# Layer 1's rope kept in its projection's PSUM bank, with the high part rounded on ScalarE

## The chip, the cores and the metric

One Trainium2 chip, all 8 of its cores; each core computes 256 of the 2 x 1024 tokens' rows (every fourth group of 32) of the last stages and shares nothing with the others while it runs. The metric is the device time in microseconds of the slowest core. Engines: PE is TensorE, ACT is ScalarE, DVE is VectorE, POOL is GpSimd, SP is SyncE, whose queue issues the transfers.

## The reference, cut to what matters

Four blocks follow one another on x (2 x 1024 x 256), each with a layer norm ahead and a residual: attention, a ternary feed-forward block, a second attention ("layer 1") and a block of experts. The change lies in layer 1:

```python
q = (h @ Wq).reshape(N, S, 32, 64).transpose(0, 2, 1, 3)     # 32 query heads
k = (h @ Wk).reshape(N, S, 8, 64).transpose(0, 2, 1, 3)      # 8 key groups, 4 heads each
v = (h @ Wv).reshape(N, S, 8, 64).transpose(0, 2, 1, 3)
q, k = _rope(q), _rope(k)                # x * cos + rot(x) * sin, rot swaps neighbours (one negated)
scores = (q @ k.T + alibi) / 8           # per head
scores = 30 * tanh(scores / 30)
probs = softmax(where(causal, scores, -inf))
out = (probs @ v) @ Wo + bo
```

The matmuls of the projections and of the scores take their operands in two parts, high (rounded to fp32r) and low (the rest), so that a product is a sum of two or three matmuls.

## The kernel before, in words

`layer1_attention` runs after the ternary block. Its loop goes over 8 groups g and, in each, over 6 chunks of key blocks, (0), (1), (2), (3), (4, 5), (6, 7): 48 steps s = 6 g + c, in 50 rounds. The own 256 queries of 4 heads are the columns; since the mask is causal, block kb needs 256 - 32 kb of the queries, so chunks get narrower.

What each engine does in round s, in the order of its own queue:

- **TensorE**: scores(s + 2) into one of two slots of PSUM (it waits until tanh(s), the last reader of that slot, is done), mix(s - 2) (probabilities times values, after the masks of that step), then the items of the round.
- **ScalarE**: tanh(s + 1) from PSUM, then exp(s). In rounds 36 to 43 it also rounds weights of the expert block.
- **GpSimd**: the causal masks of step s, one per block, then the sine product of the items of the round.
- **VectorE**: `add_up(s - 2)`, which adds the probabilities of the step's blocks onto block 0 (for the denominators), then `split` of the items of round s - 1, then the items of round s: `rotate` for a q or k, `normalise` for a denominator, `add_output` for an output projection.

The **items** are the small TensorE jobs that stand between the scores: ("k", pair, half) and ("q", g) projections, ("den", g), the denominators, and ("wo", g), the output projection. Four items of the front (k(0, 0), q(0), k(0, 1), q(1)) run ahead of the loop, among the value projections. Then k(1, 0) stands in round 1, k(1, 1) in 5, q(2) in 4; q(3), k(2, 0) in 10, 11; from there a q in round 6 m + 4, a k in 6 m + 5, wo in 6 m + 1 and den in 6 m + 3. The last q, q(7), stands in round 34, the last k in 29. Items take two PSUM banks, 6 and 7, in turn: item n waits until the bank of item n - 2 is given back (`freed`).

**Rope** of an item, before: VectorE's `rotate` reads the bank twice, a shuffle that swaps neighbours into `swapped` (L1402) and the product with cos into `straight` (L1404). After these two the bank is free. GpSimd multiplies `swapped` by sin (`turn_sines`, L1317). One round later `split` on VectorE adds the two in SBUF (L1415), rounds the sum into the high part (L1430) and subtracts that from it for the low part (L1432). SyncE's queue, in its own order (`place_queries`, `place_keys`), moves the parts to the tiles `queries`, `keys_hh` and `keys_la`, from which the scores' matmuls read; for k(0, 0) and q(0) ScalarE copies what stays in its own partitions (`copy_keys`, `copy_queries`). Before the scores can start, q(0) and k(0, 0) must be moved.

Of the kernel before, what the change touches and what calls it, by code (L numbers as in the profile page):

```python
# [11 lines left out]
P = 128  # L12
# [1049 lines left out]
def layer1_attention(nc, rows, next_rows, own, ident, psum, arena, queries, keys_hh, keys_la, wv_parts, wk_parts, wq_parts, wo1, bias, aux, scales, out_bank,  # L1062
# [15 lines left out]
    with ExitStack() as ctx:  # L1078
# [14 lines left out]
        straight, swapped = sb("straight", [P, 2, 512]), sb("swapped", [P, 2, 512])  # L1093
# [70 lines left out]
        SIN_LAG, SPLIT_LAG = 0, 1  # L1164
# [111 lines left out]

        with nc.Block() as block:
# [65 lines left out]
            def _(act):  # L1343
# [20 lines left out]
                for t in range(TT):  # L1364
# [5 lines left out]
                    if t == TT // 2:  # L1370
                        copy_keys(act)
                    if t == TT // 2 + 1:
                        copy_queries(act)
                    if t == TT - 1:
                        tanh(0)
                    act.wait_ge(value_filled, t + 1)
                    nc.scalar.activation(values[:, t, :], psum[:, VALUE_BANK(t), :], ACT.Copy).then_inc(values_done, 1)
                for s in range(ROUNDS):
                    if s + 1 < STEPS:
                        tanh(s + 1)  # L1380
# [12 lines left out]
            def _(dve):  # L1393
                def rotate(it):
# [3 lines left out]
                    if r >= 2:  # L1398

                        dve.wait_ge(split_done, r - 1)  # L1400
# [3 lines left out]
                    nc.vector.tensor_tensor(table_view(it, straight[:, r % 2, :]), table_view(it, bank),  # L1404
                                            table(it, cos_sb), ALU.mult).then_inc(rotated, 1)

                def split(it):

                    r, kind = nth_rope[it], it[0]
                    mine = [i for i in ropes if i[0] == kind]  # L1410
                    before = mine.index(it)

                    dve.wait_ge(roped, r + 1)
                    dve.wait_ge(rotated, 2 * r + 2)
                    nc.vector.tensor_tensor(straight[:, r % 2, :], straight[:, r % 2, :], swapped[:, r % 2, :],  # L1415
                                            ALU.add).then_inc(summed, 1)
                    dve.wait_ge(summed, r + 1)

                    if kind == "q" and it[1] >= 2:
                        last = it[1] - 1 if it[1] > 2 else 0  # L1420
                        dve.wait_ge(queries_in[last % 2], queries_moved(last))
                        if last == 0:
                            dve.wait_ge(placed, PLACED)
                    elif kind == "k" and before >= 2:
                        _, pair, half = mine[before - 1] if before > 2 else mine[0]
                        dve.wait_ge(keys_in[half], keys_moved(pair, half))
                        if before == 2:
                            dve.wait_ge(placed, KEYS_PLACED)
# [91 lines left out]
                for s in range(ROUNDS):  # L1520
                    if LAG <= s < LATE_STEP + LAG:
                        add_up(s - LAG)
                    for it in step_items[s - SPLIT_LAG] if s >= SPLIT_LAG else []:
                        if it in nth_rope:
                            split(it)
# [550 lines left out]
```

## Time and profile before

| what | us |
|---|---|
| median of 3 runs (403.72 to 406.25) | 405.49 |
| span of the profiled execution, slowest core (core 3) | 402.5 |
| spans of the 8 cores | 393.2 to 402.5 |
| PE busy | 373.4 (93%) |
| DVE busy | 289.4 (72%) |
| ACT busy | 217.0 (54%) |
| POOL busy | 140.7 (35%) |

The span runs from the first to the last instruction of the core that took longest; the page shows no other time for that execution. Shares are means over stages with different limits. Layer 1's attention takes about the stretch from 231 to 386 us of the span, its rounds that from 255 on. A busy PE is a row of matmuls that are pipelined, so "93%" doesn't say that it is at its peak; the waits say what it waited for.

### The profile page before, as it was taken

The numbers are of one execution on the slowest core, as the hardware profiler recorded it, in microseconds if no ns is written. First come the engines' busy times: TensorE is split into PE (matmuls) and PEld (weight loads), VectorE is DVE, ScalarE is ACT, GpSimd is POOL, SyncE is SP. The second block draws the span as 40 slices with busy tenths as digits, with TensorE's granted clock in tenths as the row PEclk, the third lists the DMA queues.
The fourth block names the chain that finished last, engine by engine and source line by source line (L and its number), as shares of the span: only waits on it lengthen the run. The fifth ranks groups of instructions, "written<-read, shape, count | busy, mean of one in ns | idle before, by whom it ended". The sixth has DMA issues, their size and how long they took to land. (4 is left out here: it accounts for less than half of the span.)

```text
span 402.5 us, 7251 instructions; the slowest of 8 cores (393.2 to 402.5 us)
## 1 busy us (share of the span) xinstructions
PE 373.4 (93%) x2688; PEld 237.4 (59%) x2688; DVE 289.4 (72%) x489; ACT 217.0 (54%) x369; POOL 140.7 (35%) x136
## 2 busy tenths in 40 slices
PE   8989998999999999998999797597999999999986
PEld 8744556335445445456787575454657556556585
DVE  2556997558788785226747689269999999996863
ACT  1231352456776777872665565387455556487421
POOL 0037006999000000000565013067356464595300
PEclk9998998569999999999999999899999999999999
DMA  7775322320440000000940074633273743630010
GB/s 138 224 205 126 70 42 49 66 48 4 79 81 5 2 2 3 2 2 0 344 182 2 0 182 111 166 78 96 66 167 89 221 116 90 167 86 26 25 54 26
DMA packets 21742, 34.63 MB, mean 86 GB/s; under 512 B 5128, under 2 KB 12296, under 8 KB 21580
## 3 DMA queue, kind: packets, MB, share of 16 engines
q1 hardware_dynamic: 20524, 32.59, 31.8%
q0 software_dynamic: 768, 1.18, 1.4%
q10 hardware_dynamic: 416, 0.40, 0.5%
q8 instruction: 22, 0.36, 0.4%
q14 instruction: 12, 0.10, 0.1%
HBM read 14.96 MB, written 0.72 MB: 39 GB/s over the span
## 5 line engine op out<-in xcount | busy, mean ns | idle before, releaser
L669 ACT ACTIVATE a_probs<-psum 128x512 f32<-128x512 f32 (+2 forms) x160 | 79.0, 563 | 45.8 <-PE psum L738 23.6
L563 DVE TENSOR_REDUCE a_part_max<-psum 128x2 f32<-128x1024 f32 (+2 forms) x80 | 86.2, 1114 | 23.2 <-PE psum L738 15.0
L1361 ACT ACTIVATE arena<-psum 128x896 f32<-128x896 f32 (+4 forms) x48 | 38.9, 810 | 47.4 <-PE psum L1630 46.8
L1327 POOL TENSOR_TENSOR arena<-arena,keep_sb 128x128 f32<-128x128 f32 x64 | 49.9, 796 | 29.1 <-ACT arena L1383 29.1
L1451 DVE TENSOR_TENSOR arena<-arena 128x896 f32<-128x896 f32 (+6 forms) x52 | 48.5, 933 | 3.5 <-PE psum L1651 1.2
L730 PE MATMUL psum<-a_q,a_k 50*128 50x512 f32 (+3 forms) x192 | 41.1, 443 | 2.8 <-DMA a_q<-a_max_low 1.0
L831 PE MATMUL psum<-a_probs,a_values 128*17 128x512 f32 (+3 forms) x384 | 43.5, 529 | 0.0
L1629 PE MATMUL psum<-queries,keys_hh 128*128 128x512 f32 (+4 forms) x96 | 36.9, 389 | 6.3 <-DMA queries<-a_q_low 5.4
L1651 PE MATMUL psum<-arena,a_values 128*64 128x512 f32 (+7 forms) x256 | 41.1, 424 | 1.1 <-POOL arena L1327 1.0
L730 PE MATMUL psum<-a_k,a_q 48*128 48x512 f32 (+3 forms) x192 | 38.8, 433 | 3.0 <-DMA a_k<-a_kl 2.1
L1383 ACT ACTIVATE arena<-arena 128x896 f32<-128x896 f32 (+4 forms) x48 | 40.2, 840 | 0.0
L1317 POOL TENSOR_TENSOR a_swapped<-a_swapped,sin 128x512 f32<-128x512 f32 x16 | 20.5, 1285 | 55.8 <-DVE a_swapped L1402 55.8
L730 PEld LDWEIGHTS psum<-a_q,a_k 50*128 50x128 f32 x192 | 19.9, 194 | 33.9 <-ACT a_probs L669 31.4
L2003 POOL CAST keys_hh<-arena 112x1024 fp32r<-112x1024 f32 x1 | 1.0, 1038 | 95.3 <-DMA arena<-key_aux 95.3
L1629 PEld LDWEIGHTS psum<-queries,keys_hh 128*128 128x128 f32 x96 | 18.5, 193 | 24.1 <-issue 19.8
L1630 PE MATMUL psum<-queries,keys_la 128*128 128x512 f32 (+4 forms) x96 | 32.5, 348 | 0.0
L730 PEld LDWEIGHTS psum<-a_k,a_q 48*128 48x128 f32 x192 | 20.0, 200 | 14.5 <-issue 9.2
L839 PE MATMUL psum<-a_ones 128*128 128x128 f32 x156 | 25.5, 310 | 1.0 <-DVE a_ones L622 1.0
L839 PEld LDWEIGHTS psum<-a_ones 128*128 128x128 f32 x156 | 21.6, 213 | 3.3 <-issue 1.6
L1651 PEld LDWEIGHTS psum<-arena,a_values 128*64 128x64 f32 x256 | 13.7, 135 | 14.7 <-issue 8.1
L1018 PE MATMUL psum<-xh,queries 128*128 128x512 f32 x48 | 19.2, 400 | 1.9 <-PEq L464 1.2
L1630 PEld LDWEIGHTS psum<-queries,keys_la 128*128 128x128 f32 x96 | 18.7, 194 | 1.5
(193 smaller groups left out, 685.2 us busy)
## 6 DMA issues: line engine op xcount, KB each, us to landing
keys_hh<-a_k_high SPq DMA_DIRECT2D x26, 128.0 KB, 2.3
queries<-a_q_high SPq DMA_DIRECT2D x26, 128.0 KB, 2.4
a_raw<-w SPq DMA_DIRECT2D x3, 768.0 KB, 10.4
arena<-wq SPq DMA_DIRECT2D x1, 2048.0 KB, 12.4
a_wo<-wo SPq DMA_DIRECT2D x8, 256.0 KB, 3.9
queries<-a_q_low SPq DMA_DIRECT2D x13, 128.0 KB, 2.4
keys_la<-a_k_low SPq DMA_DIRECT2D x12, 128.0 KB, 2.4
rows<-x SPq DMA_DIRECT2D x4, 256.0 KB, 7.8
```

The costliest lines, as they stand in the source:

```text
L563: nc.vector.reduce_max(part_max[:, u % 2, s, :, pair:pair + per, qb], scores, AXIS.X).then_inc(free, 1)
L669: nc.scalar.activation(to[:, pair:pair + per, par, :], score_bank(c, par, per * (512 - q0)).rearrange("k (b n) -> k b n", b=per), ACT.Exp, ...
L730: last = nc.tensor.matmul(to[par], first, second, start=True, stop=mask is None)
L831: last = nc.tensor.matmul(psum[32 * h:32 * h + HD0 + 1, OUT, q0:512], values[:, kb, QUAD * UNITS[u][0] + h, :], probs[:, g % GROUP_SLOTS, ...
L839: nc.tensor.matmul(psum[:, bank, 0:P], ones[:, :], ones[:, :], start=True, stop=True)
L1327: nc.gpsimd.tensor_tensor(part, part, keep[:, :].unsqueeze(1).broadcast_to([P, REP, OB]), ALU.mult).then_inc(masks_done, 1)
L1361: nc.scalar.activation(to, scores, ACT.Tanh, scale=1.0 / (30.0 * HD1 ** 0.5)).then_inc(tanhs_done, 1)
L1383: nc.scalar.activation(chunk(s), chunk(s), ACT.Exp, scale=30.0).then_inc(exps_done, 1)
L1451: nc.vector.tensor_tensor(to, to, of, ALU.add).then_inc(adds_done, 1)
L1629: nc.tensor.matmul(to, hh[:, cols], mine[:, 0], start=True, stop=False)
L1630: last = nc.tensor.matmul(to, la[:, cols], mine[:, 1], start=False, stop=True)
L1651: last = nc.tensor.matmul(out[:, :, OB * kb:OWN], values[:, kb, HD1 * g:HD1 * g + HD1], prob(s, kb)[:, :, a, :], start=(kb == 0), stop=(kb ...
```

## The change

Rope stays in the bank. `rotate` writes the product with cos back into the bank, in place, behind a wait for the shuffle. `split` is taken apart. `sum_parts`, on VectorE one round after `rotate` (SUM_LAG = 1), adds `swapped` onto the bank in place. `high_part`, on ScalarE two rounds after (HIGH_LAG = 2), rounds the bank into the high part; it stands ahead of the round's tanh and takes over the waits for the tile's earlier transfers. `low_part`, on VectorE two rounds after (LOW_LAG = 2), subtracts the high part from the bank. The tile `straight` goes. The bank is given back after the low part. In the front, TensorE's values 4, 5 and 6 are put between the four items.

```diff
@@ -1090,7 +1090,7 @@
         HOME = [slice(HD1 * a, HD1 * a + HD1) for a in range(2)]
         AWAY = HOME[::-1]
         probs = [arena[:, at_block[NB] * n:at_block[NB] * (n + 1)] for n in range(2)]
-        straight, swapped = sb("straight", [P, 2, 512]), sb("swapped", [P, 2, 512])
+        swapped = sb("swapped", [P, 2, 512])
         high = {kind: sb(f"{kind}_high", [P, 512], FP32R) for kind in "qk"}
         low = {kind: sb(f"{kind}_low", [P, 512], FP32R) for kind in "qk"}
@@ -1161,7 +1161,7 @@
         LAG = 2
-        SIN_LAG, SPLIT_LAG = 0, 1
+        SIN_LAG, SUM_LAG, HIGH_LAG, LOW_LAG = 0, 1, 2, 2
         FIRST = [("k", 0, 0), ("q", 0), ("k", 0, 1), ("q", 1)]
         ROUNDS = STEPS + LAG
         step_items = [[] for _ in range(ROUNDS)]
@@ -1273,6 +1273,25 @@
                 nc.scalar.activation(queries[0][HOME[0], part, :, 0, :], hi[HOME[0], :, :], ACT.Copy).then_inc(placed, 1)
             act.wait_ge(split_done, r + 1)
             nc.scalar.activation(queries[0][HOME[1], 0, :, 1, :], lo[HOME[1], :, :], ACT.Copy).then_inc(placed, 1)
+
+        def high_part(act, it):
+
+            r, kind = nth_rope[it], it[0]
+            mine = [i for i in ropes if i[0] == kind]
+            before = mine.index(it)
+
+            if kind == "q" and it[1] >= 2:
+                last = it[1] - 1 if it[1] > 2 else 0
+                act.wait_ge(queries_in[last % 2], queries_moved(last))
+                if last == 0:
+                    act.wait_ge(placed, PLACED)
+            elif kind == "k" and before >= 2:
+                _, pair, half = mine[before - 1] if before > 2 else mine[0]
+                act.wait_ge(keys_in[half], keys_moved(pair, half))
+                if before == 2:
+                    act.wait_ge(placed, KEYS_PLACED)
+            act.wait_ge(summed, r + 1)
+            nc.scalar.activation(parts_of(it)[0].bitcast(FP32R), psum[:, item_bank(number[it]), :], ACT.Copy).then_inc(high_done, 1)
         with nc.Block() as block:
             @block.sync
@@ -1368,14 +1387,21 @@
                         act.wait_ge(rows["std_ready"], 2)
                         nc.scalar.activation(table_loaded[:, :], rows["std"][:, 0:1], ACT.Tanh)
                     if t == TT // 2:
+                        high_part(act, FIRST[0])
                         copy_keys(act)
                     if t == TT // 2 + 1:
+                        high_part(act, FIRST[1])
                         copy_queries(act)
+                        high_part(act, FIRST[2])
                     if t == TT - 1:
+                        high_part(act, FIRST[3])
                         tanh(0)
                     act.wait_ge(value_filled, t + 1)
                     nc.scalar.activation(values[:, t, :], psum[:, VALUE_BANK(t), :], ACT.Copy).then_inc(values_done, 1)
                 for s in range(ROUNDS):
+                    for it in step_items[s - HIGH_LAG] if s >= HIGH_LAG else []:
+                        if it in nth_rope:
+                            high_part(act, it)
                     if s + 1 < STEPS:
                         tanh(s + 1)
                     if s < STEPS:
@@ -1397,39 +1423,28 @@
                     dve.wait_ge(item_filled, n + 1)
                     if r >= 2:
-                        dve.wait_ge(split_done, r - 1)
+                        dve.wait_ge(summed, r - 1)
                     bank = psum[:, item_bank(n), :]
                     nc.vector.stream_shuffle(swapped[:, r % 2, :], bank, [i ^ 1 for i in range(32)])\
                         .then_inc(rotated, 1)
-                    nc.vector.tensor_tensor(table_view(it, straight[:, r % 2, :]), table_view(it, bank),
+                    dve.wait_ge(rotated, 2 * r + 1)
+                    nc.vector.tensor_tensor(table_view(it, bank), table_view(it, bank),
                                             table(it, cos_sb), ALU.mult).then_inc(rotated, 1)
-                def split(it):
-
-                    r, kind = nth_rope[it], it[0]
-                    mine = [i for i in ropes if i[0] == kind]
-                    before = mine.index(it)
-
+                def sum_parts(it):
+
+                    r = nth_rope[it]
+                    bank = psum[:, item_bank(number[it]), :]
                     dve.wait_ge(roped, r + 1)
                     dve.wait_ge(rotated, 2 * r + 2)
-                    nc.vector.tensor_tensor(straight[:, r % 2, :], straight[:, r % 2, :], swapped[:, r % 2, :],
-                                            ALU.add).then_inc(summed, 1)
-                    dve.wait_ge(summed, r + 1)
-
-                    if kind == "q" and it[1] >= 2:
-                        last = it[1] - 1 if it[1] > 2 else 0
-                        dve.wait_ge(queries_in[last % 2], queries_moved(last))
-                        if last == 0:
-                            dve.wait_ge(placed, PLACED)
-                    elif kind == "k" and before >= 2:
-                        _, pair, half = mine[before - 1] if before > 2 else mine[0]
-                        dve.wait_ge(keys_in[half], keys_moved(pair, half))
-                        if before == 2:
-                            dve.wait_ge(placed, KEYS_PLACED)
+                    nc.vector.tensor_tensor(bank, bank, swapped[:, r % 2, :], ALU.add).then_inc(summed, 1)
+
+                def low_part(it):
+
+                    r = nth_rope[it]
                     hi, lo = parts_of(it)
-                    nc.vector.tensor_copy(hi.bitcast(FP32R), straight[:, r % 2, :]).then_inc(high_done, 1)
                     dve.wait_ge(high_done, r + 1)
-                    nc.vector.tensor_tensor(lo.bitcast(FP32R), straight[:, r % 2, :], hi.bitcast(FP32),
+                    nc.vector.tensor_tensor(lo.bitcast(FP32R), psum[:, item_bank(number[it]), :], hi.bitcast(FP32),
                                             ALU.subtract).then_inc(split_done, 1)
                 def add_up(s):
@@ -1505,13 +1520,17 @@
                 normalise_rows(nc, dve, rows, 1, xn)
                 rotate(k0)
                 low_rows(nc, dve, rows, 1, NORM_BANKS)
-                split(k0)
+                sum_parts(k0)
                 rotate(q0)
-                split(q0)
+                low_part(k0)
+                sum_parts(q0)
+                low_part(q0)
                 rotate(k1)
+                sum_parts(k1)
                 rotate(q1)
-                split(k1)
-                split(q1)
+                low_part(k1)
+                sum_parts(q1)
+                low_part(q1)
                 nc.vector.memset(ones[:, :], 1.0).then_inc(setup, 1)
                 dve.wait_ge(taken, 16 * TT)
@@ -1520,9 +1539,12 @@
                 for s in range(ROUNDS):
                     if LAG <= s < LATE_STEP + LAG:
                         add_up(s - LAG)
-                    for it in step_items[s - SPLIT_LAG] if s >= SPLIT_LAG else []:
+                    for it in step_items[s - LOW_LAG] if s >= LOW_LAG else []:
                         if it in nth_rope:
-                            split(it)
+                            low_part(it)
+                    for it in step_items[s - SUM_LAG] if s >= SUM_LAG else []:
+                        if it in nth_rope:
+                            sum_parts(it)
                     for it in step_items[s]:
                         if it in nth_rope:
                             rotate(it)
@@ -1595,7 +1617,7 @@
                     it = ITEMS[n]
                     if it in nth_rope:
-                        return rotated, 2 * nth_rope[it] + 2
+                        return split_done, nth_rope[it] + 1
                     if it[0] == "den":
                         return recip_done, RECIP_STEPS * it[1] + 1
                     return wo_added, it[1] + 1
@@ -1670,10 +1692,11 @@
                 pe.wait_ge(rows["high_ready"], 2)
                 item(q0)
+                value(TT // 2)
                 item(k1)
+                value(TT // 2 + 1)
                 item(q1)
-                for t in range(TT // 2, TT - 1):
-                    value(t)
+                value(TT // 2 + 2)
                 pe.wait_ge(values_done, TT // 2)
```

## Rows read from the trace of the kernel before

**Rows 1.** Waits of PE, 255 to 365 us: total, times, longest

```profile
PE psum L1629 <- DMA queries<-a_q_low: 5.4, 1, 5.4
PE psum L1581 <- DVE arena L1451: 3.1, 5, 1.3
PE psum L1651 <- POOL arena L1327: 1.0, 1, 1.0
```

**Rows 2.** Timeline of PE: start, us, engine, line, what [idle before]

```profile
289.61 0.34 PE L1629 MATMUL psum<-queries,keys_hh 128*128 128x384 f32 x1
...
291.31 0.41 PE L1629 MATMUL psum<-queries,keys_hh 128*128 128x320 f32 x1
...
292.58 1.99 PE L1590 MATMUL psum<-a_wo,a_context 128*128 128x256 f32 x8
294.22 0.58 PE L1629 MATMUL psum<-queries,keys_hh 128*128 128x512 f32 x1
...
298.32 1.08 PE L1581 MATMUL psum<-arena,a_ones 128*64 128x512 f32 x4 [0.42 <-DVE arena L1451]
...
302.77 0.37 PE L1629 MATMUL psum<-queries,keys_hh 128*128 128x448 f32 x1
```

**Rows 3.** Timeline of DVE over the same period

```profile
286.71 0.74 DVE L1402 STREAM_SHUFFLE a_swapped<-psum 128x512 f32<-128x512 f32 x1
...
287.94 1.56 DVE L1451 TENSOR_TENSOR arena<-arena 128x640 f32<-128x640 f32 x1
289.43 0.95 DVE L1415 TENSOR_TENSOR a_straight<-a_straight,a_swapped 128x512 f32<-128x512 f32 x1
290.41 0.56 DVE L1430 CAST a_q_high<-a_straight 128x512 fp32r<-128x512 f32 x1
...
292.85 2.14 DVE L1451 TENSOR_TENSOR arena<-arena 128x512 f32<-128x512 f32 x2
...
303.02 0.73 DVE L1402 STREAM_SHUFFLE a_swapped<-psum 128x512 f32<-128x512 f32 x1
```

**Rows 4.** Timeline of ACT over the same period: tanh(13) and tanh(14)

```profile
287.53 0.92 ACT L1361 ACTIVATE arena<-psum 128x896 f32<-128x896 f32 x1 [1.82 <-PE psum L1630]
...
290.51 0.81 ACT L1361 ACTIVATE arena<-psum 128x768 f32<-128x768 f32 x1 [1.11 <-PE psum L1630]
```

**Rows 5.** Timeline of POOL over the same period

```profile
287.53 1.29 POOL L1317 TENSOR_TENSOR a_swapped<-a_swapped,sin 128x512 f32<-128x512 f32 x1 [5.33 <-DVE a_swapped L1402]
288.78 1.91 POOL L1327 TENSOR_TENSOR arena<-arena,keep_sb 128x128 f32<-128x128 f32 x2
292.43 1.27 POOL L1317 TENSOR_TENSOR a_swapped<-a_swapped,sin 128x512 f32<-128x512 f32 x1 [1.75 <-DVE a_swapped L1402]
```

**Rows 6.** Timeline of all engines in the ternary block

```profile
193.71 0.70 DVE L951 TENSOR_TENSOR psum<-psum,f_gate 128x512 f32<-128x512 f32 x1 [0.41 <-ACT f_gate L987]
...
194.44 0.60 ACT L997 ACTIVATE f_hidden_h<-psum 128x512 fp32r<-128x512 f32 x1 [0.77 <-DVE psum L951]
```

**Rows 7.** Timeline of all engines, rounds 2 to 4

```profile
265.47 0.93 DVE L1415 TENSOR_TENSOR a_straight<-a_straight,a_swapped 128x512 f32<-128x512 f32 x1 [0.83 <-POOL a_swapped L1317]
...
266.56 0.50 PE L1629 MATMUL psum<-queries,keys_hh 128*128 128x512 f32 x1
...
270.24 0.74 DVE L1402 STREAM_SHUFFLE a_swapped<-psum 128x512 f32<-128x512 f32 x1
```

**Rows 8.** Timeline of all engines, rounds 35 to 37

```profile
351.69 0.37 PE L1629 MATMUL psum<-queries,keys_hh 128*128 128x448 f32 x1
...
355.11 0.41 PE L1629 MATMUL psum<-queries,keys_hh 128*128 128x320 f32 x1
```

**Rows 9.** The tile a_q_low, 231 to 262 us: its transfer

```profile
L1256 SPq DMA_DIRECT2D queries<-a_q_low x1: 591/591/591, 246.9 to 246.9; - x1
...
DMA to landing us min/median/max: 7.7/7.7/7.7
```

**Rows 10.** The tile a_k_high, 231 to 262 us: its two transfers

```profile
DMA to landing us min/median/max: 2.8/6.7/10.6
```

## The prediction

> **What bounds the kernel now.** I read the waits of TensorE first, over the 110 us in which layer 1's attention runs. The reader is to see how little it waits: once the scores have begun, 3.1 us for VectorE's adds and 1.0 us for a mask, and before them a single gap of 5.4 us for one transfer [rows 1]. So a gain here is worth at most those 4.1 us, unless the gap ahead of the scores moves.
>
> The timelines of one period come next: steps 10 to 15, with q(3) projected in round 10, k(2, 0) in round 11, wo(0) in 13 and den(1) in 15. TensorE goes from item to item with one wait of 0.42 us, at den, for VectorE [rows 2]. VectorE goes from q's shuffle at 286.71 to the next one at 303.02, a period of 16.31 us, nearly without a pause [rows 3]. ScalarE is the one with time: it waits 1.82 us ahead of tanh(13) and 1.11 us ahead of tanh(14) [rows 4]. The change gives work of the full engine to the one that has time, so it looks like a gain. What decides is where in ScalarE's queue the new instruction stands and for whom it waits.
>
> **The change part by part.** The sum is made against the profiled execution: its span is 402.5 us on the slowest core. The median of the runs is 405.49, so 3.0 us lie around the span or between executions; they are added unchanged.
>
> *VectorE loses* the cast of the high part, 0.56 us [rows 3], for each of 16 projections, and the sum gets shorter: 0.95 us from two SBUF operands beside a busy GpSimd [rows 3] against 0.70 for a product in place in a PSUM bank with one SBUF operand, which is the same form [rows 6]. Product with cos, sum and low part I all take at that 0.70. It gains a wait between shuffle and product: today an instruction without a wait begins some 0.07 before its predecessor ends (the add ends at 287.94 + 1.56 = 289.50, the sum begins at 289.43), one with a wait 0.03 after (289.43 + 0.95 = 290.38, the cast at 290.41) [rows 3]. That is 0.1 us.
>
> *ScalarE gains* one 128x512 copy out of PSUM per projection, 0.60 us, 0.03 us after VectorE's instruction that releases it (193.71 + 0.70 = 194.41, start at 194.44) [rows 6]. It stands in its round s ahead of tanh(s + 1), for the item of round s - 2. Round 12 therefore reads: high(q), tanh(13), exp(12); round 13: high(k), tanh(14), exp(13). Both rows of tanh show ScalarE already waiting there for scores that TensorE makes directly behind the projection; from now on it waits instead for VectorE's sum, which in VectorE's queue stands behind add_up. Behind the waiting ScalarE stand tanh(13) and tanh(14), and scores(15) and scores(16) on TensorE wait for these two, since the scores have two slots in PSUM. exp(12) comes later too, but mix(12) needs it only behind scores(16). The waits for the parts' earlier transfers move to ScalarE with the copy; those transfers left a period, 16 us, before, and hold nobody.
>
> *The period, walked through.* q: shuffle 286.71 to 287.45, product 287.49 to 288.19. The 640-wide add of round 11 ended at 289.50, beside GpSimd's sine product, which began 0.08 after the shuffle and ended at 288.82 [rows 3, 5]; the sine keeps its place, so I let the add end at 289.50 though it starts 0.18 later. Sum 289.43 to 290.13. ScalarE: high part 290.16 to 290.76, tanh(13) with its 0.92 [rows 4] to 291.68. scores(15) stood at 291.31 [rows 2], so TensorE is held 0.37.
>
> k: shuffle 290.06 to 290.80 (its projection was over at 289.61 [rows 2]), product 290.84 to 291.54. Its sine product begins at 290.88, as GpSimd's masks end at 288.78 + 1.91 = 290.69, and takes 1.27, to 292.15 [rows 5]. The two adds of round 12 ended at 292.85 + 2.14 = 294.99 [rows 3], 1.29 after the sine product's end at 293.70 [rows 5]; now they end at 292.15 + 1.29 = 293.44. Low part of q 293.37 to 294.07, sum of k 294.00 to 294.70, high part of k 294.73 to 295.33, tanh(14) with its 0.81 [rows 4] to 296.14. scores(16) stood at 294.22 [rows 2]: held 1.92.
>
> On TensorE, wo now waits for the low part of q, since the bank is given back later: 294.07 + 1.64 (292.58 to 294.22 [rows 2]) = 295.71. That is hidden behind tanh(14), by 0.43. From scores(16) to the next q's end TensorE needs 302.77 - 294.22 = 8.55, less the 0.42 at den [rows 2], which go: den comes at about 299.8, and the two adds that it needs stand right behind the sum that ended at 294.70. So the period grows by 1.92 - 0.42 = 1.50, to 17.81.
>
> *How often.* Four periods have both q and k (rounds 10, 16, 22, 28): 4 x 1.50 = 6.0. Ahead of them k(1, 0) of round 1: its sum began at 265.47, behind its sine product [rows 7]; with 0.70 it ends at 266.17, high part 266.20 to 266.80, tanh(4), as wide as tanh(13), to 267.72, and scores(6) stood at 266.56 [rows 7]: 1.16. The period of q(2) and k(1, 1) lasted 286.71 - 270.24 = 16.47 [rows 3, 7] and becomes 17.81: 1.34. Behind them q(7) alone (round 34): tanh(37) ends 291.68 - 286.71 = 4.97 after q's shuffle, which comes 0.25 after the projection (302.77 to 303.02 [rows 2, 3]); the projection ended at 351.69 and scores(39) stood at 355.11 [rows 8], so 356.91 - 355.11 = 1.80. Together 6.0 + 1.16 + 1.34 + 1.80 = 10.3 us.
>
> *The front.* k(0, 1) and q(1) now wait for the low parts of k(0, 0) and q(0), and the values are put between them as cover. What starts the scores is q(0)'s low transfer: issued at 246.9, it landed 7.7 us later, at 254.6 [rows 9], and of k(0, 0)'s two high transfers ahead of it in the same queue one took 10.6 us and the other 2.8 [rows 10]. A backlog of the queue sets that landing, not the issue. ScalarE's copies and the hand-over delay q(0)'s parts by some 0.6 to 1 us; cost between 0 (behind the backlog) and 1.0 (if it counts in full). I take 0, by rows 9 and 10. If TensorE ends its projections 1 us later, the gap of 5.4 us covers it [rows 1]. The parts' DMAs in the rounds leave with the same sums, within 1 us of today, for a use a period later: 0.
>
> *Bounds of the adds,* the term that no row shows in its new place. Below: no delay by GpSimd, at the 0.70 per 512 of rows 6, so 0.88 for the 640 and 1.23 for the pair. Then q's sum ends at 289.63, k's shuffle waits for its projection (289.61 + 0.25), the pair ends at 292.50, tanh(14) at 295.20: held 0.98, period + 0.56, in all 4 x 0.56 + 1.16 + 0.40 + 1.30 = 5.1. Above: the durations of today in full, pair to 293.79, period + 1.85, in all 12.2; with the front's 1.0, 13.2. I take the walk, since the sine products that hold the adds remain.
>
> **The rivals.** *VectorE's relief counts, ScalarE is not held.* For: VectorE has no idle time in the period and loses over 0.7 us at each projection; TensorE's waits for it would go, 3.1 + 1.0 [rows 1]: 402.5 - 4.1, or 401.4 by the median. It decides if k's sum ends by 294.22 - 0.81 - 0.63 = 292.78; the walk has 294.70, and even the unhindered adds 293.76. The Trainium skill, VectorE: DVE Perf Modes, Rules for kernel authors, says to "Minimize op *count*, not sems", and here one operation of five leaves VectorE; by that rule alone this rival would be the result.
>
> *The bank is held too long.* If ScalarE gets through, wo still waits for q's low part: 295.71 against 294.22, less 0.42, 1.07 in each of four periods, 4.3 in all: 409.8. Against it: it lies 0.43 behind the other hold. The Trainium skill, PSUM — Partial Sum Buffer, Summary: rules for kernel authors, says to evacuate promptly; keeping rope in the bank does the reverse, from 288.19 to 294.07, and this is the time that its rule gives.
>
> *It evens out.* If the held rounds only eat slack that TensorE's dense rows hide, it stays within 1% of 405.5. Against it: rows 2 show one wait in 16 us, so there is no slack to eat.
>
> **How the numbers follow.** A measurement of this kernel can tell about 1% (4 us) from no change. ScalarE held, 10.3 us longer, its own range 5.1 to 13.2: 0.71. Bank alone, 409.8: 0.07. Evens out: 0.09. VectorE's relief, 401.4: 0.13. Time: 405.5 + 10.3 = 415.8. The range reaches below the bank case and up to 418.7, which leaves out the relief and part of the even case. Faster 0.13, same 0.09, slower 0.78.
>
> **What would show it.** In the changed profile: ScalarE's wait for VectorE's sum ahead of its new copy, some 2 to 3 us twice a period; TensorE's waits ahead of scores(15) and scores(16) for tanh, 0.37 and 0.43, with 1.1 at wo for the low part between them (1.92 together); no wait at den; a period of 17.8. The sum on VectorE at 0.70 in every place. The first scores as late after the first projection as now. I would be wrong if the adds of rounds 11 and 12 got so short that k's sum ended before 292.8 on this clock, or if a full VectorE let TensorE run on through shorter periods.

## The result and the profile after

The changed kernel took 421.47 us in the median (419.95 to 424.71) against 404.61 for the kernel before, run beside it: a ratio of 1.0413, with an interval of 1.0319 to 1.0508. Measured once more later (below), it was 417.14 against 405.39, 1.0334 (1.0277 to 1.0392). It is slower, as forecast; the first median lies above the top of the range (418.7), the second inside it. Ratios, and medians over the cores of several runs, are taken from the runs in the faster of the chip's two states alone.

From the page of the profiled execution (core 6): its first line, the busy times, and the granted clock in 40 slices of the span:

```profile
span 418.1 us, 7251 instructions; the slowest of 8 cores (406.3 to 418.1 us)
PE 381.8 (91%) x2688; PEld 242.2 (58%) x2688; DVE 276.5 (66%) x473; ACT 223.3 (53%) x385; POOL 127.2 (30%) x136
PEclk9988997579999999999999997996999989999999
```

VectorE has 12.9 us less to do than before, GpSimd 13.5 less, ScalarE 6.3 more. The engine that was relieved was not what the end waits for. TensorE's waits from 256 to 380 us, the view of [rows 1] (total, times, longest), and ScalarE's under them:

```profile
PE psum L1651 <- ACT arena L1380: 8.2, 9, 3.2
PE psum L1651 <- DMA queries<-a_q_low: 5.0, 1, 5.0
PE psum L1612 <- DVE a_q_low L1447: 4.6, 4, 1.2
ACT a_q_high L1294 <- DVE psum L1440: 26.5, 6, 4.5
ACT a_k_high L1294 <- DVE psum L1440: 12.6, 6, 2.2
```

TensorE no longer waits for the adds (3.1 us) or for a mask (1.0). It waits 8.2 us for tanh and 4.6 for the low part ahead of wo. ScalarE stands 39 us ahead of its new copy; that is not all lost, but tanh stands behind it.

One period with a q and a k, on the three engines. TensorE, as in [rows 2]:

```profile
317.06 0.42 PE L1651 MATMUL psum<-queries,keys_hh 128*128 128x320 f32 x1 [0.28 <-ACT arena L1380]
...
319.55 1.99 PE L1612 MATMUL psum<-a_wo,a_context 128*128 128x256 f32 x8 [1.15 <-DVE a_q_low L1447]
321.55 0.50 PE L1651 MATMUL psum<-queries,keys_hh 128*128 128x512 f32 x1
...
322.56 1.08 PE L1673 MATMUL psum<-arena,a_values 128*64 128x512 f32 x4
...
324.97 1.03 PE L1603 MATMUL psum<-arena,a_ones 128*64 128x512 f32 x4
```

VectorE, as in [rows 3]:

```profile
312.12 0.73 DVE L1428 STREAM_SHUFFLE a_swapped<-psum 128x512 f32<-128x512 f32 x1
312.89 0.70 DVE L1431 TENSOR_TENSOR psum<-psum,cos 128x512 f32<-128x512 f32 x1
313.50 1.40 DVE L1466 TENSOR_TENSOR arena<-arena 128x640 f32<-128x640 f32 x1
314.82 0.68 DVE L1440 TENSOR_TENSOR psum<-psum,a_swapped 128x512 f32<-128x512 f32 x1
...
316.80 2.10 DVE L1466 TENSOR_TENSOR arena<-arena 128x512 f32<-128x512 f32 x2
318.82 0.68 DVE L1447 TENSOR_TENSOR a_q_low<-psum,a_q_high 128x512 fp32r<-128x512 f32 x1
319.42 0.68 DVE L1440 TENSOR_TENSOR psum<-psum,a_swapped 128x512 f32<-128x512 f32 x1
...
329.60 0.74 DVE L1428 STREAM_SHUFFLE a_swapped<-psum 128x512 f32<-128x512 f32 x1
```

ScalarE, as in [rows 4]:

```profile
315.60 0.60 ACT L1294 ACTIVATE a_q_high<-psum 128x512 fp32r<-128x512 f32 x1 [4.46 <-DVE psum L1440]
316.10 0.91 ACT L1380 ACTIVATE arena<-psum 128x896 f32<-128x896 f32 x1
...
320.20 0.60 ACT L1294 ACTIVATE a_k_high<-psum 128x512 fp32r<-128x512 f32 x1 [2.25 <-DVE psum L1440]
320.69 0.81 ACT L1380 ACTIVATE arena<-psum 128x768 f32<-128x768 f32 x1
```

The chain reads backwards: scores(16) behind tanh(14), that behind k's high copy, that behind k's sum on VectorE (it ends at 320.10), and that behind the two adds and q's low part. From shuffle to shuffle the period is 17.48 us, before it was 16.31.

In the period of q(2) there is no wo, and the whole hold stands in one place. TensorE, and then the windows (length; busy time of PE, PEld, DVE, ACT, POOL; then PEclk, DMA share, GB/s):

```profile
283.84 0.79 PE L1651 MATMUL psum<-queries,keys_hh 128*128 128x512 f32 x1 [3.15 <-ACT arena L1380]
...
285.63 1.98 PE L1673 MATMUL psum<-arena,a_values 128*64 128x512 f32 x4
280.00:283.00 3.00, 0.69 (x10) 0.42 (x8) 2.79 (x6) 0.75 (x3) 0.46 (x1) 0.99 0.69 165
283.00:289.00 6.00, 5.16 (x14) 2.68 (x16) 1.96 (x3) 4.69 (x8) 1.36 (x3) 0.50 0.77 182
289.00:292.00 3.00, 3.00 (x12) 1.05 (x8) 0.93 (x2) 1.02 (x2) 0.87 (x2) 0.87 0.02 3
```

While TensorE stood still for 3.15 us its granted clock fell to 0.50, the lower level (1.2 of 2.4 GHz), and the four matmuls of mix took 1.98 us. In the period shown above the same form took 1.08. Later in the same core (338 to 341 us) the clock fell once more, with holds of 0.28 and 1.16 ahead of it:

```profile
337.04 3.29 PE L1612 MATMUL psum<-a_wo,a_context 128*128 128x256 f32 x8 [1.16 <-DVE a_q_low L1447]
338.00:341.00 3.00, 3.00 (x9) 2.36 (x8) 1.62 (x3) 3.00 (x5) 0.45 (x1) 0.50 0.70 167
```

Measures per core serve all the comparisons below, since the slowest core alone mixes in when it started. The rows e1 to e9 are the experiments of the next section. The first column is when scores(0) began, over the 8 cores; the second how long it was from there to the core's end (its span less the first column), median of 8; then the time from q(2)'s shuffle to q(3)'s and from q(3)'s to q(4)'s, medians of 8; then the measured ratio.

| kernel | scores(0) at | to the end | q(2) to q(3) | q(3) to q(4) | ratio |
|---|---|---|---|---|---|
| before | 245.1 to 254.9 | 148.05 | 16.47 | 16.31 | 1 |
| changed | 245.6 to 256.3 | 159.65 | 19.06 | 17.53 | 1.0413 |
| changed, again | 245.6 to 254.4 | 159.4 | 19.06 | 17.53 | 1.0334 |
| e1_high_later | 245.6 to 255.0 | 149.95 | 15.26 | 17.10 | 1.0084 |
| e2_in_sbuf | 245.5 to 254.3 | 162.9 | 19.76 | 17.85 | 1.0363 |
| e3_all_on_vector | 244.3 to 253.3 | 143.7 | 15.78 | 15.81 | 0.9926 |
| e5_warm | 245.4 to 253.6 | 156.75 | 17.50 | 17.53 | 1.0235 |
| e6_low_first | 243.0 to 254.6 | 143.65 | 15.03 | 15.62 | 0.9906 |
| e7_sum_first | 244.5 to 256.1 | 161.75 | 15.88 | 19.7 | 1.0356 |
| e8_warm_all | 244.3 to 255.2 | 156.8 | 17.50 | 17.54 | 1.0305 |
| e9_low_first_warm | 245.3 to 256.1 | 141.6 | 14.67 | 15.62 | 0.9848 |

With the stretch ahead of scores(0), which grew by 0.4 (23.56 to 23.93 us from the first projection on), a core is 12.0 us longer. The 15.6 us between the two profiled spans are a start later by 1.4 (256.3 against 254.9) and 14.2 from there on: core 6 is one of three that lost most to the clock (161.4 to 161.8 us from scores(0) on, the other five 159.2 to 159.7).

### The profile page after: what moved, and what is told of

Same layout as the page of the kernel before. It is cut to its first block and busy times, and to the rows that moved or that the text cites. A ratio compares the mean times of both kernels' runs of the same rounds, so it can differ in the third digit from the quotient of the medians.

```text
span 418.1 us, 7251 instructions; the slowest of 8 cores (406.3 to 418.1 us)
## 1 busy us (share of the span) xinstructions
PE 381.8 (91%) x2688; PEld 242.2 (58%) x2688; DVE 276.5 (66%) x473; ACT 223.3 (53%) x385; POOL 127.2 (30%) x136
## 5 line engine op out<-in xcount | busy, mean ns | idle before, releaser
L1346 POOL TENSOR_TENSOR arena<-arena,keep_sb 128x128 f32<-128x128 f32 x64 | 36.8, 586 | 61.9 <-ACT arena L1409 61.7
L1466 DVE TENSOR_TENSOR arena<-arena 128x896 f32<-128x896 f32 (+6 forms) x52 | 45.8, 880 | 14.3 <-PE psum L1673 12.3
L1651 PE MATMUL psum<-queries,keys_hh 128*128 128x512 f32 (+4 forms) x96 | 38.0, 400 | 13.3 <-ACT arena L1380 8.2
L1380 ACT ACTIVATE arena<-psum 128x896 f32<-128x896 f32 (+4 forms) x48 | 39.0, 812 | 14.2 <-PE psum L1652 14.1
L1673 PE MATMUL psum<-arena,a_values 128*64 128x512 f32 (+7 forms) x256 | 42.5, 436 | 0.1
L1651 PEld LDWEIGHTS psum<-queries,keys_hh 128*128 128x128 f32 x96 | 19.4, 202 | 33.8 <-issue 17.0
L1652 PE MATMUL psum<-queries,keys_la 128*128 128x512 f32 (+4 forms) x96 | 33.6, 360 | 0.0
L730 PEld LDWEIGHTS psum<-a_k,a_q 48*128 48x128 f32 x192 | 20.2, 201 | 13.9 <-issue 8.7
L1612 PE MATMUL psum<-a_wo,a_context 128*128 128x256 f32 x64 | 17.0, 415 | 4.6 <-DVE a_q_low L1447 4.6
```

Of the source, the lines that this page charges most:

```text
L730: last = nc.tensor.matmul(to[par], first, second, start=True, stop=mask is None)
L1346: nc.gpsimd.tensor_tensor(part, part, keep[:, :].unsqueeze(1).broadcast_to([P, REP, OB]), ALU.mult).then_inc(masks_done, 1)
L1380: nc.scalar.activation(to, scores, ACT.Tanh, scale=1.0 / (30.0 * HD1 ** 0.5)).then_inc(tanhs_done, 1)
L1466: nc.vector.tensor_tensor(to, to, of, ALU.add).then_inc(adds_done, 1)
L1651: nc.tensor.matmul(to, hh[:, cols], mine[:, 0], start=True, stop=False)
L1652: last = nc.tensor.matmul(to, la[:, cols], mine[:, 1], start=False, stop=True)
```

## The experiments

**The rounding copy one round later.** In the changed kernel, one number:

```diff
-        SIN_LAG, SUM_LAG, HIGH_LAG, LOW_LAG = 0, 1, 2, 2
+        SIN_LAG, SUM_LAG, HIGH_LAG, LOW_LAG = 0, 1, 3, 2
```

> HIGH_LAG = 3 in the changed kernel: ScalarE's rounding copy stands one round later in its queue, behind tanh(13) and exp(12), and nothing else moves. Theory 1 (ScalarE, waiting for VectorE's sum, holds tanh, and the holds let the clock fall): the holds at scores(6), (9), (10), (15), (39) go, no cold stretch after the first period; wo's wait for the low part stays, about 1.45 us in each of four periods, period about 17.35 against 17.5; 410 to 413 us against 421.5 of the changed kernel. Theory 2 (the bank given back late is what costs): about 420 to 422, as that wait is untouched. Theory 3 (the in-place PSUM forms are slow): 420 to 422.

408.17 us against 404.32, 1.0084 (1.0045 to 1.0122). Of the 11.6 us between scores(0) and the end 9.7 go, with nothing changed but the place in ScalarE's queue. q(2)'s period, without a wo, is even shorter than before: 15.26. The others are 17.10, and TensorE's waits say why:

```profile
PE psum L1612 <- DVE a_q_low L1447: 5.7, 4, 1.4
```

That is the rival "bank held too long", by itself: 1.4 us at each of four wo. Its price is 17.10 - 16.31 = 0.79 a period, since the wait at den goes.

**Rope back in SBUF, the copy left on ScalarE.** `straight` returns, product, sum and low part use it, and the bank is free after `rotate` as it was before; the copy keeps its place ahead of tanh.

```diff
-            nc.scalar.activation(parts_of(it)[0].bitcast(FP32R), psum[:, item_bank(number[it]), :], ACT.Copy)
+            nc.scalar.activation(parts_of(it)[0].bitcast(FP32R), straight[:, r % 2, :], ACT.Copy)
...
-                        return split_done, nth_rope[it] + 1
+                        return rotated, 2 * nth_rope[it] + 2
```

> The changed kernel with rope's product and sum back in the SBUF tile straight, the bank given back after the product with cos, as before; the rounding copy stays on ScalarE at the same place, reading SBUF. Theory 1: the holds stay, with no wait at wo, but the same sum before tanh(14); the sum in SBUF takes 0.95 instead of 0.69, so holds are 0.2 to 0.3 longer: 420 to 424 us. Theory 2: the late bank is gone, so 403 to 407. Theory 3: 403 to 407.

420.57 us, 1.0363 (1.0292 to 1.0433): no better, and per core 3 us worse; 1.8 of these lie behind the last q, where the clock fell on seven of the eight cores. In the rounds TensorE waits for tanh alone:

```profile
PE psum L1650 <- ACT arena L1380: 15.5, 13, 3.2
```

So the loss isn't the bank. It comes with the copy's place on ScalarE.

**Rope in the bank, everything on VectorE.** The kernel before with only the tile exchanged: product and sum in the bank, then cast and low part from there on VectorE, SPLIT_LAG 1, the bank given back after the low part.

```diff
-                    nc.vector.tensor_tensor(straight[:, r % 2, :], straight[:, r % 2, :], swapped[:, r % 2, :],
-                                            ALU.add).then_inc(summed, 1)
+                    nc.vector.tensor_tensor(bank, bank, swapped[:, r % 2, :], ALU.add).then_inc(summed, 1)
...
-                    nc.vector.tensor_copy(hi.bitcast(FP32R), straight[:, r % 2, :])
+                    nc.vector.tensor_copy(hi.bitcast(FP32R), bank)
```

> The kernel before with rope's product, sum and bank as in the change (in place in PSUM, bank given back after the low part), but the cast left on VectorE directly behind the sum, one round after rotate. Theory 1: ScalarE waits for nobody, the low part of q ends near 291.5 on the clock of before, ahead of wo at 292.6: 403 to 407 us, period 16.2 to 16.4. Theory 2: a wait at wo or at the projections and 408 to 412. Theory 3: 412 or more.

401.46 us, 0.9926 (0.9882 to 0.9969); per core 4.35 us less than before. Its VectorE in one period:

```profile
284.18 0.69 DVE L1417 TENSOR_TENSOR psum<-psum,a_swapped 128x512 f32<-128x512 f32 x1
284.90 0.69 DVE L1431 CAST a_q_high<-psum 128x512 fp32r<-128x512 f32 x1
285.63 0.69 DVE L1433 TENSOR_TENSOR a_q_low<-psum,a_q_high 128x512 fp32r<-128x512 f32 x1
...
287.62 1.99 DVE L1452 TENSOR_TENSOR arena<-arena 128x512 f32<-128x512 f32 x2
```

The cast costs 0.13 more from the bank than from SBUF (0.56 in [rows 3]), the sum 0.26 less, the adds are shorter, and den doesn't wait in this period. Not all of the 4.35 us come from that. From scores(0) to q(2)'s shuffle it is 14.04 us in the median against 15.89 before. In the front, which has the old order, TensorE's projections now wait for their banks, here on core 5:

```profile
244.86 0.39 PE L146 MATMUL psum<-xh,wq_h 128*128 128x256 f32 x1 [2.58 <-DVE a_q_low L1433]
...
253.32 0.47 PE L1630 MATMUL psum<-queries,keys_hh 128*128 128x512 f32 x1 [1.08 <-ACT a_values L1377]
```

So TensorE is busy later, and the gap right ahead of scores(0) is 0.6 to 3.5 us long instead of 5.4 to 6.8. On five of the eight cores the first scores ran at the higher clock. From q(2)'s shuffle to the end, behind all that, it is 129.53 us against 132.27: 2.7 us for rope in the bank. One half of the change, the bank, is a small gain; the other half, the move to ScalarE at this place, turns it into a loss.

**TensorE kept busy in the first long hold.** The changed kernel, and ahead of scores(10), in the bank that is about to be overwritten, 12 matmuls that belong to no result:

```diff
                 for s in range(ROUNDS):
+                    if s == 8:
+                        for _ in range(12):
+                            nc.tensor.matmul(psum[:, OUT(1), :], keys_hh[0][0][:, 0:P], xh[:, 0, 0:512], start=True, stop=True)
                     if s + 2 < STEPS:
                         scores(s + 2)
```

> The changed kernel with 12 extra matmuls of 512 columns on TensorE in round 8, ahead of scores(10), into a bank that nothing reads before it is rewritten; they fill about 2.6 of the 3.15 us in which TensorE is held there. Theory 1 with the clock: the granted clock stays at 2.4 GHz behind the hold, scores(10) and what follows run 2 to 2.7 us shorter, q(2) to q(3) about 17.6 instead of 19.0 to 20.2 us. If the hold isn't what lets the clock fall, or the stretch is slow for another reason: 19.0 to 20.2 as now.

415.83 us against 404.32, 1.0235 (1.0142 to 1.0327). q(2)'s period is 17.50 on every core instead of 19.06 (20.0 to 20.2 on the three worst), as long as the later ones. A period of 18.9 further on, which every core of the changed kernel had once in the first trace, is left on two; on a third the clock fell in the last rounds (0.78 from 365 to 370 us).

**The same at each wo too**: 4 more such matmuls ahead of wo(0) to wo(3), with e5's 12. `warm(bank, n)` issues n of them.

```diff
                     for it in step_items[s]:
+                        if it in (("wo", 0), ("wo", 1), ("wo", 2), ("wo", 3)):
+                            pe.wait_ge(context_done, it[1] + 1)
+                            warm(OUT(it[1]), 4)
                         item(it)
```

> The changed kernel with extra matmuls in the waits: 12 of 512 columns ahead of scores(10), and 4 ahead of each wo in rounds 13, 19, 25 and 31 (about 0.9 of the 1.15 us that TensorE waits there), all into banks that nothing reads before they are rewritten. Theory 1 with the clock: no cold stretch anywhere in the rounds, all full periods at 17.5 us, q(2) to q(3) 17.5; what is left is the holds alone: 412 to 416 us. If the waits at wo don't let the clock fall: some core still shows a period of 18.9.

No period from one q to the next is longer than 17.55 on any core. The first hold is full:

```profile
268.06 3.04 PE L1710 MATMUL psum<-xh 128*128 128x512 f32 x12
271.29 0.50 PE L1651 MATMUL psum<-queries,keys_hh 128*128 128x512 f32 x1 [0.19 <-ACT arena L1380]
...
272.29 1.08 PE L1673 MATMUL psum<-arena,a_values 128*64 128x512 f32 x4
```

From the first projection to the end a core takes 180.70 us (median) against 183.72 of the changed kernel and 171.69 before. So of 12.0 us 3.0 are the clock and 9.0 the holds. The time of the slowest core doesn't show the difference to e5 or to the changed kernel: 415.82 against 405.39, 1.0305 (1.0209 to 1.0401), overlaps both intervals. The median of the 8 cores' spans does: over the runs it is 405.30 us, against 409.48 for the changed kernel and 397.55 for the kernel before, all timed together. Its slowest core began scores(0) at 255.2, and that core's clock fell in the last rounds (0.70 from 365 to 370 us), where no such matmuls stand.

**The changed kernel once more**, unaltered, timed beside e6, e7 and e8.

> The changed kernel itself once more, for a narrower interval and a second trace. Theory 1 with the clock: ratio 1.030 to 1.045, a cold stretch behind the hold at scores(10) on every core, and one period of 18.9 us on each core among those of 17.5.

417.14 us, 1.0334 (1.0277 to 1.0392). The medians of the table repeat within 0.3 us; what differs is on which cores the start is late and where the second fall of the clock comes. A period of 18.9 on each core was expected; seven had it, and core 0 had none (17.49 to 17.55 throughout).

**The sum ahead of add_up.** In the changed kernel's VectorE queue, the round's sums first, then add_up, then the low parts:

```diff
+                    for it in step_items[s - SUM_LAG] if s >= SUM_LAG else []:
+                        if it in nth_rope:
+                            sum_parts(it)
                     if LAG <= s < LATE_STEP + LAG:
                         add_up(s - LAG)
                     for it in step_items[s - LOW_LAG] if s >= LOW_LAG else []:
                         if it in nth_rope:
                             low_part(it)
-                    for it in step_items[s - SUM_LAG] if s >= SUM_LAG else []:
-                        if it in nth_rope:
-                            sum_parts(it)
```

> The changed kernel with VectorE's sum ahead of the round's add_up and low part instead of behind them. It moves the sum earlier (shorter holds of ScalarE) and the low part later (longer wait at wo), so it tells the two apart. Theory 1: q(2) to q(3), where no wo stands, falls from 19.0-20.2 to 16.0-16.6 us, with the hold at scores(10) 1.5 us shorter; the four periods with wo grow to about 18.4, since there the low part, 0.9 us later, sets the end. Theory 2 alone (only the bank matters): q(2) to q(3) stays at 19 or more.

417.89 us against 405.39, 1.0356 (1.0256 to 1.0456). TensorE's waits show both sides of it:

```profile
PE psum L1612 <- DVE a_q_low L1447: 9.4, 4, 2.4
PE psum L1651 <- ACT arena L1380: 5.0, 4, 1.9
```

q(2)'s period, which has no wo, falls from 19.06 to 15.88 in the median (16.4 to 17.4 on three cores): with the sum early, ScalarE is hardly in the way there. Where a wo stands, the low part is now late, 2.4 us instead of 1.15, and the period is 18.06 where the clock stayed and 19.5 to 19.8 where it fell (21.0 once). The hold moved; it did not go.

**Copy later and low part first.** e1, and VectorE's low parts ahead of add_up:

```diff
+                    for it in step_items[s - LOW_LAG] if s >= LOW_LAG else []:
+                        if it in nth_rope:
+                            low_part(it)
                     if LAG <= s < LATE_STEP + LAG:
                         add_up(s - LAG)
-                    for it in step_items[s - LOW_LAG] if s >= LOW_LAG else []:
-                        if it in nth_rope:
-                            low_part(it)
```

> HIGH_LAG = 3 as in e1_high_later, and VectorE's low part ahead of the round's add_up instead of behind it. Theory 1 with the wait at wo as its second part: the low part of q ends about 0.4 us before TensorE reaches wo, so the wait of 1.4 us in each of four periods goes too; periods of 15.8 to 15.9 us (TensorE's own work), 400 to 403 us, as e3_all_on_vector or a little less. If the wait at wo were set by something else than the low part's place in VectorE's queue: periods stay at 17.1 and the time at 407 to 409.

400.78 us against 405.39, 0.9906 (0.9861 to 0.995). Here the change gives what its rival "VectorE's relief" promised: per core 167.56 us from the first projection on, 4.1 less than before. From q(2)'s shuffle to the end, where the clock stayed up in both, it is 127.96 us against 129.53 in e3. So the copy on ScalarE, a round later and with the low part first, is worth 1.6 us more than rope in the bank alone. (To the end from scores(0) the two look alike, 143.65 and 143.7, since e3's first scores ran at the higher clock on five cores, which gave it that much.) ScalarE and VectorE in a period:

```profile
289.75 0.60 ACT L1294 ACTIVATE a_q_high<-psum 128x512 fp32r<-128x512 f32 x1 [0.81 <-DVE psum L1440]
290.25 0.80 ACT L1380 ACTIVATE arena<-psum 128x768 f32<-128x768 f32 x1
290.95 0.68 DVE L1447 TENSOR_TENSOR a_q_low<-psum,a_q_high 128x512 fp32r<-128x512 f32 x1
291.55 1.41 DVE L1466 TENSOR_TENSOR arena<-arena 128x512 f32<-128x512 f32 x2
292.88 0.68 DVE L1440 TENSOR_TENSOR psum<-psum,a_swapped 128x512 f32<-128x512 f32 x1
```

The copy waits 0.81 for a sum that is nearly there, tanh runs on, and the low part goes before the long adds, so wo never waits. TensorE has no wait from 284 to 301 us.

**The same, with TensorE kept busy in the gap ahead of scores(0)**: 20 more matmuls that belong to no result.

```diff
+                for _ in range(20):
+                    nc.tensor.matmul(psum[:, 0, :], xh[:, 0, 0:P], xh[:, 0, 0:512], start=True, stop=True)
                 pe.wait_ge(key_aux_in, 64)
                 pe.wait_ge(zeros_in, 32)
                 scores(0)
```

> e6_low_first with 20 extra matmuls of 512 columns ahead of scores(0), about 4.3 of the 5 us in which TensorE waits there for q(0)'s transfer, into the bank that scores(0) rewrites. The clock's part of theory 1: the first scores run at 2.4 instead of 1.2 GHz, from scores(0) to q(2)'s shuffle 14.0 to 14.3 us instead of 15.5 to 16.6, all other stretches as in e6_low_first: 398 to 400 us, ratio about 0.987. If the slow first scores have another reason: 15.5 to 16.6 and the time of e6_low_first.

397.2 us against 405.5, 0.9848 (0.9774 to 0.9922), the fastest of all. Scores(0) still begins some 5 us after the last projection, but at the higher clock. The first scores in it, and in e6 without those matmuls:

```profile
251.24 4.71 PE L1704 MATMUL psum<-xh 128*128 128x512 f32 x20
256.12 0.47 PE L1651 MATMUL psum<-queries,keys_hh 128*128 128x512 f32 x1 [0.16 <-issue]
```

```profile
254.65 0.76 PE L1651 MATMUL psum<-queries,keys_hh 128*128 128x512 f32 x1 [5.59 <-DMA queries<-a_q_low]
```

From scores(0) to q(2)'s shuffle it is 14.04 us on every core, against 15.65 in e6.

Not tried: the front's old order of TensorE's items with the rest of the change. So the front's new order is measured only together with the rest (0.4 us in all); with the old order and rope in the bank (e3) the stretch to scores(0) was 23.67 us, 0.1 more than before.

## Why the prediction was right and wrong

**ScalarE held behind VectorE: right.** Undoing the copy's place alone (e1) takes back 9.7 of 11.6 us; giving the bank back early (e2) takes back nothing.

**The walk of the period: right but for its last term.** From q's shuffle, scores(15) came after 4.94 us instead of 4.60: 0.34, forecast 0.37. To wo it was 2.49 instead of 1.27: 1.22, forecast 1.12. To scores(16) 2.00 instead of 1.64: 0.36, forecast 0.43. Together 1.92, as forecast. (As idle time the lines above show 0.28 and 1.15 at the first two places and none at the third. ScalarE's own wait ahead of q's copy was 4.46 and not the 2 to 3 that were named as a sign.) But from there to the next shuffle it was 8.05 instead of 8.80, so 0.75 came back and not 0.42. The step "less the 0.42 at den" was mis-sized: a wait of 0.42 in the trace costs more than the idle time shown, as scores(16) to den alone went from 4.10 to 3.42 (to 3.51 in e6, where nothing is held and den doesn't wait). The period grew by some 1.2 and not 1.50, four of them by 4.8 and not 6.0. The pair of adds, the term that no row showed, ended 6.78 us after q's shuffle; the walk had 6.73.

**The ends.** k(1, 0) to q(2)'s shuffle: 8.14 against 6.90, 1.24 where 1.16 was forecast. q(2)'s period without the clock (e8): 17.50 - 16.47 = 1.03 where 1.34 was forecast; the 17.81 came from the same walk and carries the same error. The tail from q(7): 52.17 (e8) against 50.62, 1.55 where 1.80 was forecast. With the front all holds make 9.0 us; 10.3 were forecast.

**The front: right to 0.4 us.** The gap ahead of scores(0) stayed (5.0 us for the same transfer), and q(0)'s low part landed 7.3 us after its issue, 7.7 in [rows 9].

**What failed: no term for the clock.** The step "The period of q(2) and k(1, 1) lasted 16.47 and becomes 17.81: 1.34" priced the hold at its own length. The period is 19.06 in the median and up to 20.2. TensorE stands still for 3.15 us on every core and comes back at the lower clock, on core 6 for the 6 us shown above. e5 shows what that costs: with other matmuls in that hold the periods are 17.50, so 1.5 us are gone on five cores and 2.5 to 2.7 on three. Together with a second fall later it is 3.0 us per core (e8). The trace of before had shown it: behind the gap of 5.4 us in [rows 1] the first matmul of scores(0) takes 0.76 us (the same form 0.50 in [rows 7]), and the granted clock of the window is at the lower level:

```profile
254.90 0.76 PE L1629 MATMUL psum<-queries,keys_hh 128*128 128x512 f32 x1 [5.43 <-DMA queries<-a_q_low]
255.00:256.00 1.00, 1.00 (x3) 0.81 (x4) 0.00 (x0) 0.00 (x0) 0.00 (x0) 0.50 0.86 214
258.00:260.00 2.00, 2.00 (x11) 1.68 (x10) 0.00 (x0) 0.40 (x2) 0.00 (x0) 1.00 0.60 145
```

The Trainium skill, TensorE: Matmul & The Clock Gate, Part 1, says that the clock is gated by how busy TensorE has been; these rows agree. The holds came out 1.3 shorter than forecast, and the clock's 3.0 were left out: per core 12.0 instead of 10.3. That the second median, 417.14, lies only 1.3 above the forecast is luck in part, as these two errors have opposite signs.

**The range.** It was made for a sum that every core has. The metric is the slowest core's, and cores differ in the start of the rounds by 8 to 12 us in every kernel here, and in the changed one also in what the clock takes. That the two meet on the same core in some executions and not in others explains the profiled span (1.4 + 14.2). The median of the 8 cores' spans was nearly the same in both measurements of the changed kernel, 409.15 and 409.48 us over the runs, 12 above the 397.0 to 397.55 of the kernel before. The slowest core lay at 418.4 in the one and at 415.35 in the other, at 402.5 before. So 12.0 us per core alone give some 417.5, inside the range, and the rest of the 421.47 is how far the slowest core lay above the others. The prediction's step "they are added unchanged", which carries a sum for one core over to the slowest of eight, was off by some 4 us there. Why the slowest core lay further off in the first measurement stays open, as does where the differences in the start come from.

**The rivals.** "The bank is held too long" was there, at wo, inside the larger hold, and 0.79 a period when alone (e1; 1.07 was forecast). "VectorE's relief" was priced at 4.1, and e6 gains that per core, but only since nobody there waits for the relieved engine; 2.7 of it come with the bank alone (e3). The 4.1 had left out 0.8 us for tanh, a fourth wait of TensorE in the same stretch of before. In the change as made, k's sum came too late for it. "It evens out" fell.

## What to carry to other kernels

An instruction moved to an idle engine takes its place in that engine's queue, and all behind it wait for whatever it waits for: look up what produces its input, when, and who stands behind it, and if that is the chain to TensorE, put it a round later and let its producer's short instructions go ahead of long ones. When a hold of TensorE appears, ask what the matmuls behind it lose if the clock falls, and look behind the gaps that the trace of before already has. Not every hold costs that: the 1.66 us ahead of scores(39) in both traces of the changed kernel left the clock up on all 16 cores. Try the halves of a change apart: here the bank alone took 2.7 us off a core's rounds; the move to ScalarE made of it a loss of 3 to 4% of the time in one place and took off another 1.6 us in another (e6 and e3 from q(2)'s shuffle on: 127.96 and 129.53 us). And compare the stretch that the change touches: e3's gain to the end holds 1.85 us of clock at the first scores.

## What was not expected of the hardware

- Holds of 1.15 us at wo, with 0.3 shortly before, were followed by a fall of the clock in one period on 15 of 16 cores (18.9 us instead of 17.5), and not in the other periods with the same holds. Filling the earlier hold (e5) left it on two of eight cores. In e1, with 1.4 us at the same wo and no hold ahead of it, the clock stayed up in every period of every core. Why it falls in one period and not in the next stays open.
- Matmuls in a gap that are thrown away pay: from scores(0) to q(2)'s shuffle 1.6 us per core for 20 of them ahead of scores(0) (e9 against e6).
- GpSimd's masks got shorter, though nothing of them was changed. The group on the page of before, and of the changed kernel:

```profile
L1327 POOL TENSOR_TENSOR arena<-arena,keep_sb 128x128 f32<-128x128 f32 x64 | 49.9, 796 | 29.1 <-ACT arena L1383 29.1
```

```profile
L1346 POOL TENSOR_TENSOR arena<-arena,keep_sb 128x128 f32<-128x128 f32 x64 | 36.8, 586 | 61.9 <-ACT arena L1409 61.7
```

VectorE's sum took 0.95 us with two operands in SBUF and 0.68 with one, beside the same GpSimd. The Trainium skill, SBUF — State Buffer, Who interferes with whom, says that a VectorE instruction with two SBUF inputs contends with a GpSimd instruction that reads SBUF, and one with at most one, outside the two-port modes, does not; the two durations agree. In e2, with both operands in SBUF again, the sum took 0.94 us beside GpSimd's masks (at 295.96 us on core 5) and 0.68 while GpSimd did nothing (at 300.86). For the masks the sum's operands are the smaller part: with them back in SBUF (e2) a mask still took 616 ns in the mean, against 702 with rope in the bank and all on VectorE (e3). The rest, which e2 has too, goes along with the cast that left VectorE and the masks' new places in time; no run separates these two.
